# Reordering the first block of an attention and sign-weight FFN kernel: rotation, conversion, first weight loads

**Profile.** How to read it: one execution, slowest core, us unless ns; L and a number is a source line. 1 busy time by engine, 2 the same in 40 slices (tenths; PEclk the granted TensorE clock), 3 DMA queues, 4 the chain that set the end, 5 groups by cost and what they waited for, 6 DMA issues and landing times.

```text
span 1526.8 us, 31016 instructions; the slowest of 8 cores (1520.7 to 1526.8 us)
## 1 busy us (share of the span) xinstructions
PE 1488.9 (98%) x11120; PEld 1014.6 (66%) x11120; DVE 831.3 (54%) x1923; ACT 540.8 (35%) x1004; POOL 89.1 (6%) x164
## 2 busy tenths in 40 slices
PE   5899999999999999999999999999999999999998
PEld 2346888884444788887444488888644458888853
DVE  4687777675465645554237555444434654445424
ACT  4345656544253333331122243333103233334211
POOL 2101011012110000000010000000010000000000
PEclk9999999999999999999999999999999999999999
DMA  9965887897883678876473276687554247666732
GB/s 290 314 239 166 231 210 192 215 204 259 271 274 125 191 187 193 198 173 195 158 210 101 93 229 176 187 201 184 164 202 155 95 141 181 169 176 176 197 125 83
DMA packets 182773, 287.47 MB, mean 188 GB/s; under 512 B 121312, under 2 KB 121440, under 8 KB 180064
## 3 DMA queue, kind: packets, MB, share of 16 engines
q1 hardware_dynamic: 163712, 207.88, 49.3%
q0 software_dynamic: 18912, 77.61, 15.8%
HBM read 217.29 MB, written 41.94 MB: 170 GB/s over the span
## 4 chain that ended last, share of the span: by engine, by line
PE 92%; DMA 4%; DVE 2%; issue 1%; ACT 1%; SPq 1%; DVEq 0%; ACTq 0%
PE ps L858 50%; PE ps L743 12%; PE ps L915 12%; PE ps L765 7%; PE ps L936 4%; PE ps L778 3%; DMA ringF<-k0b 3%; PE ps L794 2%; PE ps L814 2%; DMA ringF<-k 1%; DMA ringP<-wps 0%; SPq L380 0%; ACT ringP L997 0%; DVE ringF L1178 0%; ACT g L1065 0%
## 5 line engine op out<-in xcount | busy, mean ns | idle before, releaser
L858 PE MATMUL ps<-h,ringF 128*128 128x256 f16 x6368 | 707.1, 273 | 0.3 <-DVE s L1336 0.3
L858 PEld LDWEIGHTS ps<-h,ringF 128*128 128x128 fp8e4 x6368 | 617.2, 98 | 84.4 <-issue 10.5
L743 PE MATMUL ps<-xn,ringF 128*128 128x512 f16 x1024 | 238.6, 383 | 5.1 <-DVE ringF L1180 5.1
L1018 ACT ACTIVATE P<-T,mng 128x384 f16<-128x384 f32 (+2 forms) x256 | 149.4, 584 | 140.7 <-DVE mng L1351 140.7
L743 PEld LDWEIGHTS ps<-xn,ringF 128*128 128x128 fp8e4 x1024 | 100.9, 99 | 129.1 <-issue 11.1
L915 PE MATMUL ps<-ringF,h 128*128 128x512 fp8e4 x768 | 171.0, 379 | 0.0
L1004 ACT ACTIVATE h<-ps,small 128x512 f16<-128x512 f32 x128 | 87.8, 688 | 220.9 <-PE ps L743 220.9
L1351 DVE CUSTOM_DVE_ANT_0 T<-ps,mask 128x384 f32<-128x384 f32 (+2 forms) x256 | 124.3, 528 | 39.5 <-PE ps L794 39.3
L915 PEld LDWEIGHTS ps<-ringF,h 128*128 128x128 f16 x768 | 75.2, 98 | 89.9
L765 PE MATMUL ps<-xn,ringP 128*128 128x512 f16 x512 | 122.9, 383 | 5.9 <-DVE qT L1277 3.2
L1329 DVE TENSOR_TENSOR s<-s,ps 128x512 f32<-128x512 f32 x40 | 27.5, 687 | 137.5 <-PE ps L858 83.3
(11 more groups left out here) (111 smaller groups left out, 1169.8 us busy)
## 6 DMA issues: line engine op xcount, KB each, us to landing
ringF<-k SPq DMA_DIRECT2D x130, 512.0 KB, 4.3
ringF<-w1s SPq DMA_DIRECT2D x96, 512.0 KB, 3.7
stage<-wp POOLq DMA_DIRECT2D x20, 1024.0 KB, 15.5
ringP<-wps SPq DMA_DIRECT2D x40, 512.0 KB, 5.0
ringF<-w0s SPq DMA_DIRECT2D x24, 512.0 KB, 5.5
ringF<-w2s SPq DMA_DIRECT2D x24, 512.0 KB, 3.7
wps<-ringP POOLq DMA_DIRECT2D x16, 512.0 KB, 10.2
w1s<-ringF POOLq DMA_DIRECT2D x16, 512.0 KB, 4.9
```

Of the source, the lines that this page charges most:

```text
L743: ins = e.matmul(ps[bk][:], w[:, col:col + 128], xn[:, kc * 512:kc * 512 + 512], start=kc == 0, stop=kc == 7)
L858: ins = e.matmul(ps[bk][:, fc * 256:fc * 256 + 256], w[:, col:col + 128], a[:, kc * 256:kc * 256 + 256], start=fresh and fc == 0 and kc == ...
L1018: e.activation(dst, src, AF.Exp, bias=mng[:, col:col + 1], scale=-1.0, accum_out=sums[:, col:col + 1]).then_inc(a_exp, 1)
```

**Timings so far.**

- median of 3 runs: 1529.59 us (1529.06 to 1535.23)
- the profiled execution's own time: 1528.34 us
- span of its slowest core, core 3: 1526.8 us (all: 1520.7 to 1526.8)
- TensorE busy: 1488.9 us (98%)
- VectorE, ScalarE, GpSimd busy: 831.3, 540.8, 89.1 us
- granted TensorE clock, by core: 0.998 to 1.000
- DMA in the first 75 us: 22.71 MB, mean 303 GB/s
- share of the chain that ended last: PE 92%, DMA 4%, DVE 2%

**Reference program.**

```python
def layer(x, in_proj_w, out_proj_w, k0, k1, k2, s0, s1, s2):   # x: (8, 2048, 1024)
    xn = layernorm(x)                                  # over 1024, eps 1e-5
    q, k, v = split(xn @ in_proj_w.T)                  # 16 heads of 64
    q, k = rope(q), rope(k)                            # pairs rotated by cos and sin
    scores = q @ k.T / 8, masked to 0 <= t - s < 250
    s = (softmax(scores) @ v) @ out_proj_w.T
    w = lambda b: where(b, 1.0, -1.0)                  # weights are signs
    h = 2 * relu(s0 * concat([xn, -xn]) @ w(k0))       # 2048 -> 4096
    h = 2 * relu(s1 * h @ w(k1))                       # 4096 -> 4096
    g = silu(s2 * h @ w(k2))                           # 4096 -> 1024
    return x + s * g
```

**Change tried.** Seven edits act on block 0. The order of the first weight loads and of their casts changes. The loads of the third and fourth stage buffer wait for D tiles instead of normalised input. The fourth pair of k0 tiles is loaded without waiting for a product. The first D tile is made in two parts, a quarter and the rest, ahead of the small scalar computations, and the first f unit waits for the quarter alone. ScalarE runs one Ln on a constant before its first wait. In VectorE's rounds of block 0, q is rotated first, then a D tile is converted, k rotated, and the four sums formed last.

```diff
-WP_ORDER = [("qk", 0), ("qk", 1), ("v", 0), ("v", 1), ("qk", 2), ("qk", 3), ("qk", 4), ("qk", 5), ("qk", 6),
+WP_ORDER = [("qk", 0), ("qk", 1), ("qk", 2), ("v", 0), ("v", 1), ("qk", 3), ("qk", 4), ("qk", 5), ("qk", 6),
             ("v", 2), ("v", 3), ("qk", 7)]
-WP_CASTS = {-1: 2, 0: 3, 1: 5, 2: 6, 3: 7, 4: 8, 5: 9, 6: 12, 7: 12}
+WP_CASTS = {-1: 2, 0: 2, 1: 4, 2: 6, 3: 7, 4: 8, 5: 9, 6: 12, 7: 12}
...
             for g in range(8):
-                if g >= 3:
-
-                    e.wait_ge(p_f0, [5, 9, 12, 15, 19][g - 3])
+                if g >= 4:
+
+                    e.wait_ge(p_f0, [9, 12, 15, 19][g - 4])
                 load(("a", g), dk0a.ap()[g])
                 load(("b", g), dk0b.ap()[g])
...
                 elif n >= 2:
-                    e.wait_ge(v_xn, 2 * (n - 1))
+
+                    e.wait_ge(v_d0, 2 * n - 3)
                 e.dma_start(stage[n % 4][:], dwp.ap()[wp_row(kind, j)]).then_inc(s_stage[n % 4], 16)
...
                     key = ("a", g)
-                    e.wait_ge(v_d0, g + 1)
+                    if k:
+                        e.wait_ge(v_d0, g + 1)
+                    else:
+                        e.wait_ge(v_d00, 1)
...
             e.wait_ge(g_set, 3)
+
+            e.activation(lnst[:, 30:31], eps[:], AF.Ln, bias=eps[:])
             for t in range(4):
                 ln_inv(t)
...
             ln_norm(3, xb0[3])
+
+            ring_wait(e, ("a", 0))
+            ring_wait(e, ("b", 0))
+            for cols, done in ((slice(0, 1024), v_d00), (slice(1024, 4096), v_d0)):
+                a, b2 = ring_tile(("a", 0))[:, cols], ring_tile(("b", 0))[:, cols]
+                or2(b2)
+                diff(a, b2, a, done)
             e.wait_ge(s_const, 16)
...
             e.tensor_scalar_mul(sg[:, 1:2], sg[:, 1:2], H2_SCALE).then_inc(v_scal, 1)
-            conv0(0)
...
                 for r in range(8):
+                    if b and r != 5:
+                        h1_sums(b, [0, 1, 2, 3, 4, 0, 5, 6][r])
+                    rope(b, r, 0)
                     if b == 0 and r in (0, 1, 2, 4, 5):
                         conv0({0: 3, 1: 4, 2: 5, 4: 6, 5: 7}[r])
-                    if r != 5:
+                    rope(b, r, 1)
+                    if b == 0 and r != 5:
                         h1_sums(b, [0, 1, 2, 3, 4, 0, 5, 6][r])
-                    rope(b, r, 0)
-                    rope(b, r, 1)
                     if b == 0 and r >= 5:
                         for q in {5: (1,), 6: (2,), 7: (5, 3)}[r]:
                             wsum(0, q)
```

More of the change, by code:

```diff
@@ L186, in build_nc @@
     v_d0 = sem("dve_D")
+    v_d00 = sem("dve_D_first_quarter")
     v_conv = sem("dve_conv")
```

**Estimate beforehand.** It took TensorE in block 0's first 80 us to be bound by VectorE and loads. Of about 13 us, 5 to 9 are kept, less about 2.1 for the last sums: net 3 to 7, likeliest 6, giving 1523.5 us, range 1516 to 1530.

**Outcome.** About level: a run takes 0.21% more time than it did.

The changed kernel takes 1533.18 us (median of 20 runs) against 1530.74 us for the kernel before on the same chip: ratio 1.0021, 95% interval 1.0011 to 1.0031. That is slower by 0.2%, and over the top of the forecast range. The profiled execution took 1534.71 us.

The account below looks back on a forecast made before the run.

Parts of the forecast that it names:

- the sixth tile lands at 66 to 70 us: Block 0, fourth k: the sixth D tile's load lands then, so the fourth k starts at 72 to 76 us, not 81.19.
- 5 to 9 us kept: Block 0, up to the fourth k: what remains of about 13 us once the later fifth and sixth tiles are counted.
- The waits for a rotated q go away: TensorE in block 0: three gaps, 2.08, 2.73 and 1.11 us, each ending 0.25 us after a rotated q is written, vanish.
- The start comes 2.0 us earlier: TensorE's first product in block 0: starts near 19.2 us instead of 21.19, the first D quarter being ready in time.
- The first activation table brings almost nothing: Start of block 0: loading the activation table early gains almost nothing, since the input loads pace that stretch.
- The load wait behind the third D tile: TensorE's first gap in block 0, 1.86 us, waiting for a load; counted as 1.9 us gained if nothing new waited.
- the sum of 13 us without new waits: First 80 us of block 0: 2.0 + 1.9 + 5.9 + 3.3, about 13 us gained if nothing new waited.
- The slow matmuls behind the waits: TensorE after the gaps at 51.20 and 64.42 us: groups of eight matmuls and successors lose about 3.3 us, counted as gained.
- The four sums at the end cost 2.1 us: Block 0's last round on VectorE: sums now after the last rotation, ahead of the first products' weight sums, cost about 2.1 us.

**Why the prediction was wrong.**

It forecast 1523.5 us, a gain of 6 us, and the kernel became 2.4 us slower. The main cause is the late store of the first D tile. (VectorE makes eight such tiles, the first layer's weights, each from a loaded pair of byte tiles.) The change makes the fourth weight load wait for the third D tile, and in GpSimd's queue the stores of the first two tiles stand behind that load. The first store was issued at 35 to 40 us instead of 21 to 22 us, the fifth pair, which needs that tile's slot, could be asked for only at 46.6 us (mean of the cores) instead of 40.2, and the share of the DMA engines between 28 and 47 us fell from 0.97 to 1.01 down to 0.68 to 0.86 on the eight cores. So the sixth tile, though asked for no later than before (48.4 us against 48.7), was converted from 72.7 us on instead of 67.6. On VectorE the rotation that frees k's bank stands behind this conversion, and the fourth k followed 5.7 us after the conversion's start (5.69 to 5.86 us on the eight cores): at 78.4 us, where it was 78.7 before. From there to the last v unit nothing changed (49.62 us on average before and after). The earlier start and the shorter way from the sixth tile to the fourth k, 5.7 us instead of 11.1, were thus used up by the late tile, and the last round's sums cost 2.8 us more. With the two stores alone put ahead of that weight load the fourth k started at 72.4 us, the mean span of the cores fell by 6.8 us and the kernel took 1527.5 us.

- **The step that failed: the sixth tile lands at 66 to 70 us.** The prediction saw that the first store now stands behind the fourth weight load and that the fifth tile's load starts later, but it gave that delay no size: 66 to 70 us is about when the sixth tile was converted before (65.7 to 70.1 us on the eight cores). From it came a fourth k at 72 to 76 us and 5 to 9 us kept. The conversion began at 69.3 to 75.5 us. On core 3, whose rows the prediction used, it was 75.53 us, and the fourth k started at 81.22 us, against 81.19 us before: nothing was kept. The mechanism was right: 75.53 us, plus 2.8 us of conversion, 2.6 us of rotation and 0.25 us, gives 81.18 us. With no gain there, the forecast's own 2.1 us for the last sums would have made it a loss; 2.4 us was measured.
- **A wait of the third k was not named.** The conversion of the fifth tile stands ahead of the rotation that frees the third k's bank, and the third k waited 6.1 us on average, as much as the three q waits that the change removed had cost (6.2 us). But the sixth tile alone would have held the fourth k to within 0.2 us of where it started, on every core.
- **The waits for a rotated q go away: right.** All three are gone on every core. With the old order of a round and the new loads the kernel took 1539.2 us, so the order itself is worth its place.
- **The start comes 2.0 us earlier: right.** The first unit starts at 19.24 us instead of 21.31 (mean of the cores).
- **The first activation table brings almost nothing: nothing in the runs speaks against it,** but it was not tried alone.
- **The load wait behind the third D tile, 1.9 us, counted as gone in the sum of 13 us without new waits: wrong.** On core 3 it fell to 1.28 us, but averaged over the cores it was 0.8 us before and is 0.8 us now, and two cores also wait 1.2 and 1.6 us for the second tile; TensorE starts earlier and asks for both sooner.
- **The slow matmuls behind the waits, 3.3 us, counted as gone in the same sum: wrong on core 2,** where the eight matmuls behind the third k's wait took 3.18 us instead of 1.89.
- **The four sums at the end cost 2.1 us: right place, somewhat small.** The stretch from the last v unit to the fourth product grew by 2.76 us on average; on four cores the two waits are followed by about 1.67 us of slower matmuls (8.81 us for a group that takes 7.15). With these sums alone put back, the mean span fell by 2.4 us.
- **One core stood for all.** Core 3 was the slowest before, with a wait of 1.86 us for the third tile; on four other cores that wait was under 0.8 us or absent.

With both the stores put ahead and the last sums put back the kernel took 1523.9 us, 0.4% under the kernel before: a gain of the forecast's size was there, and these two orderings had taken it.

The Trainium skill, on the page "DMA: Bandwidth & Descriptors", section "Anatomy of one DMA — SWDGE (gpsimd) path", says that the DMA engines themselves do not wait on semaphores, since the issuing sequencer does it before dispatch. The trace agrees: the store of a tile that was ready by 19.83 us was issued 0.52 us after the load ahead of it, at 36.68 us.

**What to carry to other kernels.**

When a load is made to wait, look at what stands behind it in the same issuing queue: here a wait meant for one weight load held back a store, the store held a buffer, and the buffer held the next load. When work is moved on an in-order engine, follow every result that comes after it, not the one that was meant to gain: q was freed, and k took its place in the wait. When a load starts later, give its landing a new number before building on it, and do the same for the load behind it: the sixth pair was asked for on time and still landed 5 us late behind the fifth. Read this on all cores: the slowest was core 3 in the profiled execution before and core 2 in the one after.

**What was not expected of the hardware.**

- Short waits close together were followed by a lower clock of TensorE on some cores and not on others. With 0.56 and 1.25 us of wait ahead of the first product and 2.09 us ahead of the second, 64 matmuls took 8.81 us on core 2, and the granted clock over 129 to 142 us was 0.87: part of the stretch ran at the lower of its two levels, 1.2 GHz. Four of the eight cores show this, and on a fifth the 32 matmuls of the first product took 5.32 us instead of 3.65. On the other three the same waits left the group at 7.15 us, so the waits alone do not settle it. With the last round's sums put back the wait of 1.25 us is gone; waits of 0.49 and 1.68 us left the clock on core 2 at 1.00, and the same group took 7.15 us on all eight cores.
- In the changed kernel the span of the slowest core lies some 5 us over that of the average core: 1532.2 us against 1527.2 us, both as means over its executions. A single late load on a single core can make up such a difference. In the profiled execution it was this one, on core 2, in VectorE's and TensorE's timelines:

```profile
279.13 0.69 DVE L1191 TENSOR_SCALAR ringF<-ringF 128x1024 uint32<-128x1024 uint32 x1 [8.14 <-DMA ringF<-k]
```

```profile
281.90 5.32 PE L863 MATMUL ps<-h,ringP 128*128 128x256 f16 x32 [4.36 <-DVE s L1336]
```

VectorE waited 8.14 us for a second-layer weight tile, TensorE 4.36 us for VectorE, and 32 matmuls then took 5.32 us instead of the 3.66 us of the groups beside them. Why this load came late on this core was not tried.
